# Weight split and normalising moved from GpSimd to VectorE in an attention kernel

## The chip, the cores and the metric

The kernel runs on one core of one Trainium2 chip. The metric is the device time of one execution in microseconds: 1740.73 us as the median of three runs (1736.27 to 1740.93). TensorE is called PE here, VectorE DVE, ScalarE ACT, GpSimd POOL and SyncE SP, as in the profile.

## What is computed

One transformer block with adaptive layer norm: attention over 4 batches of 1024 tokens with 128 features and 16 heads of 64, and then a mixture of four small experts. The change is in the attention part, which is this:

```python
h = _layernorm(x, axis=-1) * (1 + ca) + sa
qkv = X @ W_qkv + b_qkv                      # X is h
Q, K, V = jnp.split(qkv, 3, axis=-1)         # per head
scores = jnp.einsum('bhqd,bhkd->bhqk', Q, K) / np.sqrt(DK).astype(np.float32)
attn = jax.nn.softmax(scores, axis=-1)
out = jnp.einsum('bhqk,bhkv->bhqv', attn, V)
return out @ W_fc + b_fc
x = x + ga * attention
```

Everything is float32.

## The kernel before

The attention stage works through 32 head pairs (4 batches by 8 pairs of heads). Every engine has its own hand-written program, and the engines meet in semaphores. `run_pairs` unrolls bodies 0 and 1, then loops over bodies 2 to 29 two at a time, and unrolls bodies 30 and 31. A body `pair(n, u)` has eight steps, `d` = 0 to 7. A pair has two halves (`ch`) of 512 queries, and each half has eight blocks of keys, so a step handles two blocks: steps 0 to 3 belong to half 0, steps 4 to 7 to half 1.

The main flow of a step:

- PE computes two groups of plain scores for the pair after this one (`maxima`, into `ps_mx`), DVE takes their negated row maxima (`reduce_max`, two reductions a group). PE may write the next group only when DVE has reduced the last one (`mx_red`), since `ps_mx` has room for one group. The order on PE is: first group, the scores of two key blocks, second group, then the products with V of the step before, then one more unit of other work.
- PE computes the exact scores of two key blocks, with keys and queries split into a high and a low part (`scores`); ACT takes their exponentials (`exponentials`, into `PR`); PE multiplies them with V (`times_v`).
- POOL adds the exponentials of a half up, seven additions of 128x1024 (into `ACC`), each as soon as its exponential is there.

Beside this run the chores of other pairs, one to a step (the table `LATE`): projections of K, Q and V for the next pair, and the output projection (`fc`) of the last one. Two of the chores are what the change is about:

- `split_w(m, u)`: the projections of Q and K need the weights of pair `m` as a high part and a low part. ACT makes the high part `Whi` (in its step 6 for pair n+2), and then the low part `Wlo` = `Wraw` - `Whi` is computed in two instructions of 128x128, one for each head.
- `normalise(m, ch)`: the sums of a half go from PE through ACT and by DMA into a narrow layout, DVE inverts them (`invert`, when the table `RECIP` says), and by two more DMAs on SP's queue they come back spread over all partitions into `SUM`. Then `O` = `O` * `SUM`, one instruction of 128x512. PE's `fc` unit of the same pair waits for it (`o_norm`), at the end of step 3 for half 0 and of step 7 for half 1.

All operands of these two are in SBUF. Before the change both stand in POOL's program, between the additions: the normalising behind addition 3 of a half, the split behind addition 5 of half 1. For the very last pair DVE already has its own copy of the normalising in `last`. Where body 1 runs, DVE also has six one-time operations on the gate rows (`gate_rows`, L745 to L755), and in the setup stage DVE normalises tokens (L278) while POOL subtracts high parts (L186).

Of the kernel before, what the change touches and what calls it, by code (L numbers as in the profile page):

```python
# [22 lines left out]
F32 = mybir.dt.float32  # L23
F32R = mybir.dt.float32r
ACT = mybir.ActivationFunctionType
ALU = mybir.AluOpType
# [303 lines left out]
def attention_stage(nc, g):  # L330
# [7 lines left out]
    with ExitStack() as ctx:  # L338
# [6 lines left out]
        def sem(name):  # L345
# [11 lines left out]
        Wraw = sb("Wraw", [P, 2, 2, 3, 64])  # L357
        Whi = sb("Whi", [P, 2, 2, 64], F32R)
        Wlo = sb("Wlo", [P, 2, 2, 64], F32R)
# [3 lines left out]
        SUM = sb("SUM", [P, 2, 512])  # L363
        R8 = sb("R8", [P, 8])
        O = sb("O", [P, 2, 512])
# [13 lines left out]
        s_init, s_gb, s_mask = sem("a_init"), sem("a_gate_rows"), sem("a_mask")  # L379
# [10 lines left out]
        added, sums_8, recip_row, recip_in = sem("added"), sem("sums_8"), sem("recip_row"), sem("recip_in")  # L390
# [3 lines left out]

        LATE = {0: ("k", 1, 0), 1: ("k", 1, 1), 2: ("q", 1, 0), 3: ("fc", -1, 0), 4: ("q", 1, 1), 5: ("v", 1, 0),
                6: ("v", 1, 1), 7: ("fc", -1, 1)}
        RECIP = {0: 0, 4: 1}
        LAST_ON_POOL = 6

        def has(n):  # L400
            return not isinstance(n, int) or 0 <= n < NP
# [109 lines left out]
        @block.gpsimd  # L511
        def _(pool):
            G = nc.gpsimd

            def split_w(m, u):
                pool.wait_ge(w_hi, m + 1)
                for h in range(2):
                    last = G.tensor_tensor(Wlo[:, :, h, :], Wraw[:, u, h, 0:2, :], Whi[:, :, h, :].bitcast(F32), ALU.subtract)
                last.then_inc(w_lo, 1)

            def normalise(m, ch):
                pool.wait_ge(recip_in, 32 * (2 * m + ch + 1))
                pool.wait_ge(o_copied, 2 * m + ch + 1)
                G.tensor_tensor(O[:, ch, :], O[:, ch, :], SUM[:, ch, :], ALU.mult).then_inc(o_norm, 1)  # L524

            def first():
                split_w(0, 0)
                G.memset(one_r[:, :].bitcast(F32), 1.0).then_inc(s_init, 1)
                G.memset(NM[:, :, :, :].bitcast(F32), 0.0).then_inc(s_init, 1)
                G.memset(mask[:, :, :], 1.0).then_inc(s_mask, 1)  # L530
                pool.wait_ge(s_mask, 1)

                for h in range(2):
                    G.affine_select(out=mask[half(h), :, :], in_=mask[half(h), :, :], compare_op=ALU.is_equal, fill=0.0,
                                    base=0, pattern=[[-1, 4], [0, P]], channel_multiplier=1).then_inc(s_mask, 1)
                pool.wait_ge(s_mask, 3)
                split_w(1, 1)

            def pair(n, u):
                for ch in range(2):  # L540
                    chunk = 2 * n + ch
                    wait(pool, sums_mm, chunk - 1)
                    for t in range(1, LAST_ON_POOL if isinstance(n, int) and chunk == 2 * NP - 1 else 8):
                        pool.wait_ge(exp_done, 16 * n + 8 * ch + t + 1)
                        a = PR[:, 0, :, :] if t == 1 else ACC[:, ch, :, :]
                        if t > 1:
                            pool.wait_ge(added, 7 * chunk + t - 1)
                        G.tensor_tensor(ACC[:, ch, :, :], a, PR[:, t, :, :], ALU.add).then_inc(added, 1)  # L548
                        if t == 3 and has(n - 1):
                            normalise(n - 1, ch)  # L550
                        if t == 5 and ch == 1 and has(n + 2):
                            split_w(n + 2, u)

            run(pool, pair, first)

        @block.scalar
# [86 lines left out]
        def _(dve):  # L643
            D = nc.vector

            def reduce_max(m, u, ch, i, kc, count):

                if i == 0 and kc == 0:
                    wait(dve, mx_both, 2 * m + ch - 1)
                for h in range(2):  # L650
                    dve.wait_ge(mx_done, 2 * count + h + 1)
                    D.tensor_reduce(NMH[:, ch, h, i, kc:kc + 1], ps_mx[:, h, :], AX, ALU.max, negate=True).then_inc(mx_red, 1)  # L652
                if i == 3 and kc == 1:
                    dve.wait_ge(mx_red, 2 * count + 2)
                    wait(dve, rows_t, 2 * m + ch - 1)
                    D.tensor_reduce(NM[:, ch, :, 0:4], NMH[:, ch, :, :, :], AX, ALU.min).then_inc(mx_both, 1)

            def mask_rows(m, ch):
                dve.wait_ge(rows_t, 2 * m + ch + 1)
                wait(dve, scored, 16 * m + 8 * ch - 8)  # L660
                rows = ps_mx[:, 0, 0:P].unsqueeze(1).to_broadcast([P, 4, P])
                D.tensor_tensor(BQ[:, ch, :].rearrange("p (i q) -> p i q", i=4), rows, mask[:, :, :], ALU.mult).then_inc(neg_rows, 1)  # L662
# [32 lines left out]
            def invert(m, ch):  # L695

                dve.wait_ge(sums_8, 32 * (2 * m + ch + 1))
                D.reciprocal(R8[:, :], R8[:, :]).then_inc(recip, 1)

            def normalise(m, ch):  # L700

                dve.wait_ge(recip_in, 32 * (2 * m + ch + 1))
                dve.wait_ge(o_copied, 2 * m + ch + 1)
                D.tensor_tensor(O[:, ch, :], O[:, ch, :], SUM[:, ch, :], ALU.mult).then_inc(o_norm, 1)

            def first():
                dve.wait_ge(s_init, 2)
                early_part("k", 0, 0, 0)
                late_part("k", 0, 0, 0)
                early_part("k", 0, 0, 1)  # L710
                late_part("k", 0, 0, 1)
                early_part("q", 0, 0, 0)
                for k in range(9):
                    reduce_max(*group(0, 0, k), k)
                    if k == 1:
                        early_part("q", 0, 0, 1)
                dve.wait_ge(s_mask, 3)
                mask_rows(0, 0)

            def pair(n, u):  # L720
                for d in range(8):
                    if d % 4 == 0 and (d or has(n - 1)):
                        mask_rows(n, d // 4)
                    k = 2 * d + 9
                    if has(group(n, u, k)[0]):
                        reduce_max(*group(n, u, k), 16 * n + k)
                    x = late_at(n, u, d - 1)
                    if x:
                        early_part(*x)
                    if has(group(n, u, k + 1)[0]):  # L730
                        reduce_max(*group(n, u, k + 1), 16 * n + k + 1)
                    if x:
                        late_part(*x)
                    if d in RECIP and has(n - 1):
                        invert(n - 1, RECIP[d])
                    if isinstance(n, int) and n == 1 and d < 6:
                        gate_rows(d)

# [852 lines left out]
```

## Time and profile before

| what | value |
|---|---|
| median of three runs | 1740.73 us |
| the profiled execution | 1740.93 us |
| its span, first to last instruction | 1739.2 us |
| PE busy | 1602.2 us (92%) |
| DVE busy | 1100.3 us (63%) |
| ACT busy | 928.0 us (53%) |
| POOL busy | 1230.6 us (71%) |
| mean granted PE clock | 0.966 |

The attention stage takes from about 40 to 1513 us of the span. Times are microseconds from the start of the span. In a row of the timeline the columns are: start, duration, engine, line of the kernel, operation, output<-inputs, shapes, number of instructions run together, and in brackets how long the engine had been idle before and who ended the wait. In a table by stretch each engine has its busy time and its number of instructions; PEclk is the share of full speed that the clock was granted, where 1.00 is 2.4 GHz and 0.50 is 1.2 GHz. PEld is PE's weight load, which overlaps with its matmuls.

### The profile page before, as it was taken

How to read it: one execution, taken by the hardware profiler on the slowest of the kernel's cores; microseconds unless marked ns; L12 is line 12 of the kernel's file. 1: busy time of each engine (PE TensorE's matmuls, PEld its weight loads, DVE VectorE, ACT ScalarE, POOL GpSimd, SP SyncE). 2: the span in 40 equal slices, each digit the busy share in tenths (PEclk: the TensorE clock that was granted, in tenths of full speed). 3: DMA queues.
4: the chain of work that ended last, by engine and by line, in shares of the span. 5: the costliest groups of instructions: out<-in, count | busy, mean ns of one | idle time of the engine just before them, and what ended most of it. 6: DMA issues, size and time to landing. Idle time of an engine off the chain costs nothing. (4 is left out here: it accounts for less than half of the span.)

```text
span 1739.2 us, 29611 instructions
## 1 busy us (share of the span) xinstructions
PE 1602.2 (92%) x8907; PEld 852.4 (49%) x8907; DVE 1100.3 (63%) x2465; ACT 928.0 (53%) x1369; POOL 1230.6 (71%) x643
## 2 busy tenths in 40 slices
PE   3699999999999999999999999999999999656996
PEld 2344444444444444444444444444444444244886
DVE  6467666666666666666666666666666665387887
ACT  3354555555555555555555555555555554226874
POOL 3177888888888888888888888888888888420134
PEclk8599999999999999999999999999999999768999
DMA  2000000010001100000100010100111000300101
GB/s 88 23 24 20 27 25 29 31 31 31 31 31 31 31 31 31 31 31 31 31 31 28 27 31 30 31 31 31 30 31 31 31 26 15 92 0 25 39 30 31
DMA packets 60738, 54.41 MB, mean 31 GB/s; under 512 B 23677, under 2 KB 46746, under 8 KB 60698
## 3 DMA queue, kind: packets, MB, share of 16 engines
q1 hardware_dynamic: 60544, 53.90, 10.1%
q8 instruction: 19, 0.31, 0.1%
q14 instruction: 21, 0.17, 0.0%
q10 hardware_dynamic: 154, 0.03, 0.0%
HBM read 31.35 MB, written 2.36 MB: 19 GB/s over the span
## 5 line engine op out<-in xcount | busy, mean ns | idle before, releaser
L548 POOL TENSOR_TENSOR ACC<-ACC,PR 128x1024 f32<-128x1024 f32 x382 | 907.6, 2376 | 138.2 <-ACT PR L615 118.9
L652 DVE TENSOR_REDUCE NMH<-ps_mx 128x1 f32<-128x512 f32 x1024 | 659.3, 686 | 410.0 <-PE ps_mx L828 409.9
L615 ACT ACTIVATE PR<-ps_s 128x1024 f32<-128x1024 f32 x512 | 502.6, 1020 | 208.4 <-PE ps_s L852 207.9
L863 PE MATMUL ps_o<-PR,V 128*64 128x512 f32 x2048 | 495.9, 605 | 0.0
L828 PE MATMUL ps_mx<-KH,QH 64*128 64x512 f32 x1024 | 253.2, 489 | 21.2 <-DVE NMH L652 11.7
L548 POOL TENSOR_TENSOR ACC<-PR 128x1024 f32<-128x1024 f32 x64 | 151.9, 2373 | 129.2 <-ACT PR L615 129.2
L863 PEld LDWEIGHTS ps_o<-PR,V 128*64 128x64 f32 x2048 | 124.1, 136 | 217.2 <-issue 164.8
L849 PE MATMUL ps_s<-QH,DL 64*128 64x512 f32 x1024 | 203.3, 390 | 0.0
L828 PEld LDWEIGHTS ps_mx<-KH,QH 64*128 64x128 f32 x1024 | 98.0, 185 | 209.2 <-issue 90.8
L846 PE MATMUL ps_s<-QH,DH 64*128 64x512 f32 x768 | 152.2, 391 | 0.0
L852 PE MATMUL ps_s<-QL,DH 64*128 64x512 f32 x768 | 152.1, 391 | 0.0
L662 DVE TENSOR_TENSOR BQ<-ps_mx,mask 128x512 fp32r<-128x512 f32 x64 | 44.2, 691 | 105.0 <-PE ps_mx L811 105.0
L849 PEld LDWEIGHTS ps_s<-QH,DL 64*128 64x128 f32 x1024 | 97.7, 185 | 21.8
L582 ACT ACTIVATE V<-ps_w 128x512 f32<-128x512 f32 x64 | 38.3, 599 | 128.5 <-PE ps_w L792 128.5
L595 ACT ACTIVATE SUM<-ps_mx 128x512 f32<-128x512 f32 x64 | 38.2, 597 | 128.0 <-PE ps_mx L805 128.0
L1288 POOL TENSOR_TENSOR e_c<-e_o,e_mv 128x512 f32<-128x512 f32 x7 | 7.3, 1042 | 125.1 <-DVE e_rs L1442 125.1
L792 PEld LDWEIGHTS ps_w<-Wraw,hcur 128*128 128x128 f32 x512 | 63.6, 195 | 51.2 <-issue 51.2
L784 PEld LDWEIGHTS ps_w<-hT_hi,Whi 128*128 128x128 f32 x128 | 24.2, 189 | 129.9 <-issue 89.0
L784 PE MATMUL ps_w<-hT_hi,Whi 128*128 (+1 forms) x128 | 64.9, 507 | 23.3 <-DVE DL L693 15.3
L574 ACT ACTIVATE Kraw<-ps_w,bias 128x512 f32<-128x512 f32 x64 | 44.1, 690 | 76.6 <-PE ps_w L786 76.6
L852 PEld LDWEIGHTS ps_s<-QL,DH 64*128 64x128 f32 x768 | 72.8, 184 | 16.3
L524 POOL TENSOR_TENSOR O<-O,SUM 128x512 f32<-128x512 f32 x62 | 79.4, 1281 | 0.0
(196 smaller groups left out, 2016.6 us busy)
## 6 DMA issues: line engine op xcount, KB each, us to landing
hcur<-hT SPq DMA_DIRECT2D x32, 512.0 KB, 3.3
SUM<-recip_rows SPq DMA_DIRECT2D x128, 128.0 KB, 2.8
Wraw<-in_L_attn_W_qkv SPq DMA_DIRECT2D x32, 192.0 KB, 2.9
x<-in_L_attn_X SPq DMA_DIRECT2D x4, 512.0 KB, 5.4
Wfc<-in_L_attn_W_fc SPq DMA_DIRECT2D x32, 64.0 KB, 1.8
R<-SUM SPq DMA_DIRECT2D x128, 2.0 KB, 1.8
hT<-in_L_attn_X SPq DMA_DIRECT2D x4, 512.0 KB, 6.6
out<-e_res SPq DMA_DIRECT2D x7, 256.0 KB, 2.3
```

The costliest lines, as they stand in the source:

```text
L524: G.tensor_tensor(O[:, ch, :], O[:, ch, :], SUM[:, ch, :], ALU.mult).then_inc(o_norm, 1)
L548: G.tensor_tensor(ACC[:, ch, :, :], a, PR[:, t, :, :], ALU.add).then_inc(added, 1)
L615: A.activation(PR[:, t, :, :], ps_s[:, t % 2, :, :], ACT.Exp, scale=SCALE).then_inc(exp_done, 1)
L652: D.tensor_reduce(NMH[:, ch, h, i, kc:kc + 1], ps_mx[:, h, :], AX, ALU.max, negate=True).then_inc(mx_red, 1)
L662: D.tensor_tensor(BQ[:, ch, :].rearrange("p (i q) -> p i q", i=4), rows, mask[:, :, :], ALU.mult).then_inc(neg_rows, 1)
L784: T.matmul(ps_w[:, :], wh, hi, start=True, stop=False)
L792: last = T.matmul(ps_w[:, i * P:(i + 1) * P], hcur[:, t * P:(t + 1) * P], Wraw[:, u, :, 2, :], start=True, stop=True)
L828: T.matmul(ps_mx[:, h, :], QH[half(h), u, q:q + P], KH[half(h), u, kc * 512:(kc + 1) * 512], start=True, stop=True).then_inc(mx_done, 1)
L846: T.matmul(ps_s[:, t % 2, h, :], hi[half(h), u, k], QH[half(h), u, q], start=False, stop=False, skip_group_check=True)
L849: T.matmul(ps_s[:, t % 2, h, :], DL[half(h), u, k], QH[half(h), u, q], start=False, stop=False, skip_group_check=True)
L852: last = T.matmul(ps_s[:, t % 2, h, :], hi[half(h), u, k], QL[half(h), u, q], start=False, stop=True, skip_group_check=True)
L863: last = T.matmul(ps_o[half(h), :], V[:, u, t, half(h)], PR[:, t, h, :], start=(t == 0), stop=(t == 7))
```

## The change

Both chores move from POOL's program into DVE's. `normalise` existed there already and is now called for all pairs; `split_w` is moved. The table `NORM` puts the normalising of the pair before behind both groups of steps 2 and 6. The split for pair n+2 comes directly behind it in step 6, and for pairs 0 and 1 it stands in `first`. `invert` moves from the end of steps 0 and 4 to the start of steps 1 and 5, which is the same place in the row of instructions except in body 1.

```diff
-        RECIP = {0: 0, 4: 1}
+        RECIP = {1: (-1, 0), 5: (-1, 1)}
+        NORM = {2: (-1, 0), 6: (-1, 1)}
         LAST_ON_POOL = 6
...
         def _(pool):
-            def split_w(m, u):
-                pool.wait_ge(w_hi, m + 1)
-                for h in range(2):
-                    last = G.tensor_tensor(Wlo[:, :, h, :], Wraw[:, u, h, 0:2, :], Whi[:, :, h, :].bitcast(F32), ALU.subtract)
-                last.then_inc(w_lo, 1)
-
-            def normalise(m, ch):
-                pool.wait_ge(recip_in, 32 * (2 * m + ch + 1))
-                pool.wait_ge(o_copied, 2 * m + ch + 1)
-                G.tensor_tensor(O[:, ch, :], O[:, ch, :], SUM[:, ch, :], ALU.mult).then_inc(o_norm, 1)
-
             def first():
-                split_w(0, 0)
...
-                pool.wait_ge(s_mask, 3)
-                split_w(1, 1)
...
-                        if t == 3 and has(n - 1):
-                            normalise(n - 1, ch)
-                        if t == 5 and ch == 1 and has(n + 2):
-                            split_w(n + 2, u)
...
         def _(dve):
+            def split_w(m, u):
+                dve.wait_ge(w_hi, m + 1)
+                for h in range(2):
+                    last = D.tensor_tensor(Wlo[:, :, h, :], Wraw[:, u, h, 0:2, :], Whi[:, :, h, :].bitcast(F32), ALU.subtract)
+                last.then_inc(w_lo, 1)
...
             def first():
+                split_w(0, 0)
                 dve.wait_ge(s_init, 2)
...
                 mask_rows(0, 0)
+                split_w(1, 1)
...
             def pair(n, u):
...
+                    if d in RECIP and has(n + RECIP[d][0]):
+                        invert(n + RECIP[d][0], RECIP[d][1])
...
-                    if d in RECIP and has(n - 1):
-                        invert(n - 1, RECIP[d])
+                    if d in NORM and has(n + NORM[d][0]):
+                        normalise(n + NORM[d][0], NORM[d][1])
+                    if d == 6 and has(n + 2):
+                        split_w(n + 2, u)
```

What now stands in a row on DVE, in the second half of body 1 (steps 5 to 7; the reductions L652 are L641 in the changed kernel, `QL` is the low part of the queries, `mod_rep` a gate row). Before:

```order
 L674 SCALAR_TENSOR_TENSOR QL<-ps_w,bias,QH 128x512
 L652 TENSOR_REDUCE NMH<-ps_mx 128x1 x2
 L755 TENSOR_TENSOR mod_rep<-mod_rep,on_rep 128x512
 L652 TENSOR_REDUCE NMH<-ps_mx 128x1 x6
 L656 TENSOR_REDUCE NM<-NMH 128x2x4
```

The six reductions are the two groups of step 6 and the first of step 7. And in the changed kernel, the same place:

```order
 L663 SCALAR_TENSOR_TENSOR QL<-ps_w,bias,QH 128x512
 L641 TENSOR_REDUCE NMH<-ps_mx 128x1 x2
 L750 TENSOR_TENSOR mod_rep<-mod_rep,on_rep 128x512
 L641 TENSOR_REDUCE NMH<-ps_mx 128x1 x4
 L693 TENSOR_TENSOR O<-O,SUM 128x512
 L632 TENSOR_TENSOR Wlo<-Wraw,Whi 128x2x64 x2
 L641 TENSOR_REDUCE NMH<-ps_mx 128x1 x2
 L645 TENSOR_REDUCE NM<-NMH 128x2x4
```

The normalising and the two halves of the split now stand between the last reductions of step 6 and the first of step 7. In the looped bodies the place is the same, without the gate row.

On POOL, in bodies 0 and 1, before (`ACC` is the running sum of a half, L548 its additions):

```order
 L548 TENSOR_TENSOR ACC<-PR 128x1024
 L548 TENSOR_TENSOR ACC<-ACC,PR 128x1024 x4
 L518 TENSOR_TENSOR Wlo<-Wraw,Whi 128x2x64 x2
 L548 TENSOR_TENSOR ACC<-ACC,PR 128x1024 x2
 L548 TENSOR_TENSOR ACC<-PR 128x1024
 L548 TENSOR_TENSOR ACC<-ACC,PR 128x1024 x2
 L524 TENSOR_TENSOR O<-O,SUM 128x512
 L548 TENSOR_TENSOR ACC<-ACC,PR 128x1024 x4
```

And in the changed kernel:

```order
 L523 AFFINE_SELECT mask<-mask 64x512 x2
 L535 TENSOR_TENSOR ACC<-PR 128x1024
 L535 TENSOR_TENSOR ACC<-ACC,PR 128x1024 x6
```

POOL has only the seven additions of each half left.

## Rows read from the trace of the kernel before

**Rows 1.** Busy time by stretch, middle of the attention stage: us and instructions.

```profile
600.00:646.00 46.00, 45.39 (x252) 22.03 (x250) 28.72 (x50) 25.80 (x36) 36.93 (x19) 1.00 0.11 34
```

**Rows 2.** Waits of PE: for whom, us in total, times, longest.

```profile
PE ps_w L784 <- POOL Wlo L518: 4.7, 1, 4.7
```

**Rows 3.** Timeline of DVE, step 6 into step 7 of a looped body.

```profile
606.14 1.29 DVE L652 TENSOR_REDUCE NMH<-ps_mx 128x1 f32<-128x512 f32 x2 [0.59 <-PE ps_mx L828]
609.53 1.29 DVE L652 TENSOR_REDUCE NMH<-ps_mx 128x1 f32<-128x512 f32 x2 [2.10 <-PE ps_mx L828]
```

**Rows 4.** Timeline of PE, the group behind that reduction.

```profile
610.87 0.50 PE L828 MATMUL ps_mx<-KH,QH 64*128 64x512 f32 x2
```

**Rows 5.** Timelines of body 1, single instructions of DVE, POOL and PE.

```profile
144.59 0.68 DVE L751 SCALAR_TENSOR_TENSOR mod_rep<-mod_rep 128x512 f32<-128x512 f32 x1
144.75 2.73 POOL L548 TENSOR_TENSOR ACC<-ACC,PR 128x1024 f32<-128x1024 f32 x1
...
150.73 2.38 POOL L548 TENSOR_TENSOR ACC<-PR 128x1024 f32<-128x1024 f32 x1 [3.25 <-ACT PR L615]
151.02 2.63 DVE L753 TENSOR_TENSOR mod_rep<-mod_rep,on_rep 128x512 f32<-128x512 f32 x1
...
155.00 0.50 PE L828 MATMUL ps_mx<-KH,QH 64*128 64x512 f32 x2 [0.72 <-DVE NMH L652]
```

**Rows 6.** Timeline of DVE at the end of the attention stage.

```profile
1496.94 2.55 DVE L764 TENSOR_TENSOR ACC<-ACC,PR 128x1024 f32<-128x1024 f32 x2 [0.60 <-POOL ACC L548]
1501.14 0.69 DVE L704 TENSOR_TENSOR O<-O,SUM 128x512 f32<-128x512 f32 x1 [1.65 <-DMA SUM<-recip_rows]
```

**Rows 7.** Timeline of POOL, same stretch as rows 3.

```profile
600.91 2.35 POOL L548 TENSOR_TENSOR ACC<-ACC,PR 128x1024 f32<-128x1024 f32 x1 [1.85 <-ACT PR L615]
...
605.68 1.27 POOL L524 TENSOR_TENSOR O<-O,SUM 128x512 f32<-128x512 f32 x1
```

**Rows 8.** Timeline of ACT, same stretch: exponentials and the weights' high part.

```profile
599.70 1.03 ACT L615 ACTIVATE PR<-ps_s 128x1024 f32<-128x1024 f32 x1 [0.44 <-PE ps_s L852]
...
604.98 1.03 ACT L615 ACTIVATE PR<-ps_s 128x1024 f32<-128x1024 f32 x1 [0.55 <-PE ps_s L852]
...
606.99 0.51 ACT L566 ACTIVATE Whi<-Wraw 128x128 fp32r<-128x128 f32 x2
...
610.23 1.03 ACT L615 ACTIVATE PR<-ps_s 128x1024 f32<-128x1024 f32 x1 [0.53 <-PE ps_s L852]
```

**Rows 9.** Timelines of DVE and POOL in the setup stage, two places.

```profile
28.84 1.38 DVE L278 TENSOR_SCALAR xn<-x,mv,rs 128x128 f32 x1
28.88 1.26 POOL L186 TENSOR_TENSOR hT_lo<-hT,hT_hi  x1
...
33.97 0.34 DVE L278 TENSOR_SCALAR xn<-x,mv,rs 128x128 f32<-128x128 f32 x1
34.10 1.33 POOL L186 TENSOR_TENSOR hT_lo<-hT,hT_hi  x1
```

**Rows 10.** Timelines of DVE and ACT, step 2 into step 3, looped body.

```profile
629.94 0.68 DVE L693 TENSOR_TENSOR DL<-ps_w,DH 128x512 fp32r<-128x512 f32 x1
632.10 0.69 DVE L652 TENSOR_REDUCE NMH<-ps_mx 128x1 f32<-128x512 f32 x1 [1.48 <-PE ps_mx L828]
...
627.70 1.01 ACT L615 ACTIVATE PR<-ps_s 128x1024 f32<-128x1024 f32 x1
```

**Rows 11.** Busy time by stretch around and behind the end of attention.

```profile
1502.40:1505.80 3.40, 1.14 (x2) 0.00 (x0) 0.77 (x2) 0.00 (x0) 0.00 (x0) 0.50 0.05 2
1546.80:1550.10 3.30, 3.30 (x17) 3.30 (x16) 2.52 (x9) 1.75 (x3) 1.26 (x1) 0.50 0.00 0
```

**Rows 12.** Timeline of PE at the end of the attention stage.

```profile
1499.60 1.08 PE L805 MATMUL ps_mx<-ACC,ones 128*64 128x512 f32 x4 [2.23 <-issue]
1501.89 1.65 PE L798 MATMUL ps_w<-O,Wfc 128*128 128x512 f32 x2 [1.21 <-DVE O L704]
```

**Rows 13.** Timeline of POOL, the first weight split.

```profile
42.65 0.86 POOL L518 TENSOR_TENSOR Wlo<-Wraw,Whi 128x128 fp32r<-128x128 f32 x2 [3.60 <-ACT Whi L566]
```

## The prediction, made before the changed kernel ran

> **What bounds the kernel now.** I read the busy table by stretch first. In a stretch in the middle of the attention stage TensorE (PE) is busy 45.39 of 46 us at the full granted clock [rows 1]. So this stage runs at PE's pace, and a microsecond matters only if PE stands still for it. I then read the waits: of POOL's work, PE waited directly for one piece that counts, the first weight split, 4.7 us at the stage's start [rows 2]. Taking work off POOL cannot bring much, then.
>
> Next comes the timeline of one step of a head pair, engine by engine, because the change adds work to VectorE (DVE). Here the coupling is tight. DVE takes the row maxima of one group (two reductions, 1.29 us together) [rows 3], and PE may compute the next group only when both are done. The reductions that begin at 609.53 end at 610.82, and PE starts the next group at 610.87 [rows 3, 4]. So whatever delays them beyond 609.53 stops PE by the same amount. Two groups are due every 5.3 us or so, and a long free stretch of DVE, 2.10 us, lies before that very reduction [rows 3]. The change puts work into it.
>
> **What the two moved operations meet.** Both have two inputs in SBUF; DVE's other regular operations in this stage have one input in PSUM, or only one tensor input. Head pair 1 shows what two SBUF inputs cost beside POOL. L753 on DVE, 128x512, lasted 2.63 us (151.02 to 153.65) while POOL's addition ran from 150.73 to 153.11: it ended 0.54 us behind POOL's end [rows 5]. The same kind of operation without POOL lasts 0.69 us, and that is the normalising itself [rows 6]. So DVE stood blocked until POOL's addition had ended. PE then waited 0.72 us for the reduction behind it [rows 5]. In the other direction, POOL's addition at 144.75 took 2.73 us instead of 2.38, because L751 had started at 144.59 [rows 5]. The Trainium skill (SBUF — State Buffer, "Who interferes with whom") has this as a rule: a VectorE instruction with two SBUF inputs and a GpSimd instruction that reads SBUF exclude each other, and the later one blocks fully. By that rule, the trace agrees: 153.65 against 153.11.
>
> **The change part by part, in the steady pair (about 600 to 612).**
> Step 6 of a pair is the costly place. The normalising of POOL at 605.68 (1.27 us) goes away [rows 7].
> 1. POOL is free at 605.7. Its next addition needs exponential 4 of its half, which ends at 604.98+1.03 = 606.01 [rows 8]. POOL starts 0.18 behind such an end (600.91 against 599.70+1.03 [rows 7, 8]), so at 606.2, and ends at 608.55 (2.38 us).
> 2. DVE reaches the normalising after the reductions at 606.14+1.29 = 607.4 [rows 3]. It is blocked until 608.55 and ends 0.54 later, at 609.1.
> 3. POOL's next addition waits for that and ends near 609.1+2.2 = 611.3 (for the 2.2: 147.48, the end of the addition of 2.73 us, less 145.27, the end of L751) [rows 5].
> 4. DVE's first half of the weight split comes directly behind the normalising; its input is ready, since ACT finished at 606.99+0.51 = 607.5 [rows 8]. POOL asked before it, so it is blocked until 611.3. It has a quarter of the columns, so I give it 0.54/4 = 0.14: 611.45.
> 5. POOL's next addition needs exponential 6, which ends at 610.23+1.03 = 611.26 [rows 8]; POOL could start near 611.45. DVE's second half starts at about 611.4, since consecutive DVE operations overlap a little. This is a race. Setup shows both endings. At 28.88 POOL's operation came 0.04 us behind the start of a DVE operation and still went first: it took 1.26 us, and the DVE operation 1.38. At 34.10 it came 0.13 behind the start of such a DVE operation, and DVE went first: 0.34 us [rows 9]. Here the distance is about 0.05, nearest to the first case, so I let POOL win: the second half is blocked until about 613.85 and ends at 614.0.
> 6. The reductions due at 609.53 begin at 613.9, end at 615.2, and PE goes on at 615.25 instead of 610.87: **4.35 us** [rows 3, 4]. Everything behind that on PE (values, sums, projection, the next pair's first scores) moves by the same amount.
> Bodies 1 to 29 have both operations: 29 x 4.35 = 126 us. Body 0 has only the split: first half blocked to about 608.55, second to about 611.0, reductions 1.5 late: 1.5 us. Bodies 30 and 31 have only the normalising, which ends at 609.1, in time.
>
> Step 2 also gets a normalising, behind the operation at 629.94+0.68 = 630.6. POOL's addition there starts behind exponential 4 (627.70+1.01) at about 628.9 and ends at 631.25; the normalising ends at 631.8, and the next reduction is due at 632.10 [rows 10]. Hidden by 0.3 us; if that cover goes (POOL 0.3 us later), each further tenth costs PE a tenth. In body 1 this step already has a blocked operation of its own, so I add 2 us there. The reciprocals keep their place between reductions in all but body 1. The results go back through SP's queue, which the change leaves alone; PE's projection at the end of steps 3 and 7 finds normalised rows several us ahead either way.
>
> **The clock** is the second cost of such gaps. Near the stage's end PE idled 2.23 and then 1.21 us, and behind it the granted clock stands at 0.50, the lower level (1.2 GHz) [rows 11, 12]. A single gap of 4.35 us is longer than those two together, so I expect the clock to fall in most pairs. The shortest low stretches are like the one at 1546.80: 3.30 us with PE busy throughout [rows 11]. At half speed such a stretch does 1.65 us of work, so it costs 1.65. Bounds: 0 (no fall) and 3.3 (two such stretches). I take one: 29 x 1.65 = 48 us.
>
> **Ends.** At the start DVE makes the first split. On POOL it took 0.86 us before PE could begin [rows 13]; DVE takes 0.3 to 0.7, bounded by a quarter of a 0.69 operation twice and by PE's two halves unoverlapped: I take -0.4 (0 to -0.6). At the end DVE waited 0.60 us for POOL's last addition [rows 6], which now comes earlier since two normalisings are gone: -0.6; beyond this DVE's own work in front sets the time, so no more is to be had.
>
> **Sum**, against the profiled execution (1740.93 us, span 1739.2, median of runs 1740.73, the same within 0.2): 1740.9 + 126 + 48 + 1.5 + 2 - 0.4 - 0.6 = **1917 us**, 10% slower.
>
> **Rivals.**
> A. DVE wins the race. The second half goes at 611.4, the reductions begin at about 611.65, PE waits 2.1 us a pair: 29 x 2.1 = 61, clock between 0 and 1.65 a pair, say 24 in all, ends and body 0 and 1 another 2.5: **1829 us** (1805 to 1855). For it: 0.05 us is all that decides. Against: the ending at 28.88. In the Trainium skill (SBUF — State Buffer, "Who interferes with whom") whoever issues first goes first; taken literally that is rival A, since DVE's second half starts first, and the operations at 28.84 and 28.88 speak against so literal a reading.
> B. Nothing of it reaches PE; this is the case on the other side. The three DVE operations go through together once POOL's running addition has ended: 608.55+0.54+0.14+0.14 plus starting costs is about 609.5, just before the reduction at 609.53. It hinges on POOL's waiting addition not getting in between the normalising and the first half. Then only the ends remain: 1740.9-1.0 = **1740 us**. For it: the length of the free stretch. Against: in setup POOL does get in between consecutive DVE operations [rows 9].
> C. The clock stays low longer than one stretch a gap, or the step-2 normalising misses its cover too: 29 x 3.3 = 96 in place of 48, or 30 x up to 2 us more: **1965 us** or somewhat above.
> D. The relief of POOL pays by more than 0.3%. PE's direct waits for POOL come to 4.7 us [rows 2], of which 3.8 are ACT's and the DMA's; I see no source for 5 us.
>
> **Chances.** Forecast 0.52, A 0.22, B 0.12, C 0.12, D 0.02. The range that leaves out B, D and the far end of C is 1800 to 1965; the forecast's own is 1870 to 1950. 0.3% (about 5 us) is what a measurement of this kernel can tell. Faster by more 0.03, within it 0.09 (most of B), slower 0.88.
>
> **What would show it.** Right: DVE's operation at L693 (normalising) with a mean near 1.5 us (1.3 in step 2, 1.8 in step 6) and L632 (split) near 2.5 (rival A: near 1.4) where unblocked it would be 0.2 to 0.3; reductions behind the split with no idle time before them; PE waiting once a pair about 4.3 us for L641's result; 2.1 us would be rival A. From the second group's reductions of step 6 to the first group's of step 7, now 606.14 to 609.53 or 3.4 us, it is then about 7.7 us; every other step keeps its length, but for those behind the gap that run at the lower clock. The granted clock in the attention slices is 0.9 or so instead of 1.0. Wrong: L632 near 0.3 us and the period unchanged (B), or the step-2 half longer too (C). POOL's additions will be partly 2.7 us instead of 2.38, at no cost of their own.

## The result, and the profile of the changed kernel

| | before | after |
|---|---|---|
| median | 1738.85 us (4 runs, 1736.27 to 1740.93) | 1833.35 us (4 runs, 1829.98 to 1837.22) |
| ratio | | 1.0545, 95% interval 1.0515 to 1.0574 |
| profiled span | 1739.2 us | 1831.9 us |
| mean granted clock of TensorE | 0.966 | 0.948 |
| PE's direct waits for DVE's reductions | 11.7 us, 10 times | 70.7 us, 38 times |

The change costs 94.5 us, 5.4%. The sign and the place were as forecast, but the forecast itself, 1917 us, is 84 us too high, and the time lies outside the forecast's own 1870 to 1950. It lies in the full range, 1800 to 1965, only because that range takes in rival A. And rival A is what happened; I had given it 0.22 and 1829 us: at the last of three meetings with POOL, DVE was let through. Ratios here leave out runs that are more than 1.5% above the fastest of the same kernel; there is one such run, of e12_gap8 below, at 1897.55 us, which its median keeps.

The page of the changed kernel (line engine operation, tiles, xcount | busy, mean ns of one | idle before it and what ended it; first the busy times):

```profile
PE 1636.5 (89%) x8907; PEld 857.5 (47%) x8907; DVE 1263.3 (69%) x2591; ACT 927.8 (51%) x1369; POOL 1152.6 (63%) x517
...
L823 PE MATMUL ps_mx<-KH,QH 64*128 64x512 f32 x1024 | 255.3, 493 | 80.9 <-DVE NMH L641 70.7
...
L693 DVE TENSOR_TENSOR O<-O,SUM 128x512 f32<-128x512 f32 x64 | 95.7, 1495 | 11.6 <-DMA SUM<-recip_rows 11.6
...
L632 DVE TENSOR_TENSOR Wlo<-Wraw,Whi 128x128 fp32r<-128x128 f32 x64 | 79.8, 1286 | 3.4 <-ACT Whi L549 3.3
```

The shortest and longest durations say more than the means do (ns, minimum/median/maximum, first and last start):

```profile
L632 DVE TENSOR_TENSOR Wlo<-Wraw,Whi x64: 276/284/2479, 42.7 to 1505.0; 128x128 fp32r<-128x128 f32 x64
...
L693 DVE TENSOR_TENSOR O<-O,SUM x64: 691/1647/2761, 138.5 to 1603.0; 128x512 f32<-128x512 f32 x64
```

A normalising is nearly always blocked in part: 1647 ns in the middle, against 691 when nothing is in the way. Of the splits one half of each pair is blocked for its whole wait (up to 2479 ns), and the other is not (0.28 us). Had POOL won the last meeting, the median would stand where it does in e10 below, at 2332.

Now the steady pair, in the step that the prediction worked through. Timelines of DVE, POOL and PE, start us, us, in brackets the idle time before and who ended it:

```profile
638.84 1.29 DVE L641 TENSOR_REDUCE NMH<-ps_mx 128x1 f32<-128x512 f32 x2 [0.59 <-PE ps_mx L823]
640.04 1.71 DVE L693 TENSOR_TENSOR O<-O,SUM 128x512 f32<-128x512 f32 x1
...
641.68 2.48 DVE L632 TENSOR_TENSOR Wlo<-Wraw,Whi 128x128 fp32r<-128x128 f32 x1
...
644.08 0.28 DVE L632 TENSOR_TENSOR Wlo<-Wraw,Whi 128x128 fp32r<-128x128 f32 x1
644.28 1.27 DVE L641 TENSOR_REDUCE NMH<-ps_mx 128x1 f32<-128x512 f32 x2
...
638.85 2.36 POOL L535 TENSOR_TENSOR ACC<-ACC,PR 128x1024 f32<-128x1024 f32 x1 [0.42 <-ACT PR L598]
...
641.28 2.72 POOL L535 TENSOR_TENSOR ACC<-ACC,PR 128x1024 f32<-128x1024 f32 x1
...
644.11 2.46 POOL L535 TENSOR_TENSOR ACC<-ACC,PR 128x1024 f32<-128x1024 f32 x1
...
645.61 0.51 PE L823 MATMUL ps_mx<-KH,QH 64*128 64x512 f32 x2 [2.04 <-DVE NMH L641]
```

Read it as turns. The normalising, started at 640.04, ends at 641.75, 0.54 us behind the end of POOL's addition (638.85+2.36 = 641.21). POOL's next addition, started at 641.28, has asked before the first half of the split, which starts at 641.68; it takes 2.72 us and ends at 644.00. The first half ends at 644.16. Then both engines ask again, DVE at 644.08 and POOL at 644.11, and this time DVE goes at once (0.28 us) and POOL is held up by less than 0.1 us. The reductions begin at 644.28. From reductions to reductions it is 5.44 us, where it was 3.4 [rows 3], and PE stands still for 2.04 us.

The stretches behind such a gap, and the bulk of the stage (us, busy us of PE, PEld, DVE, ACT, POOL with counts, granted clock, DMA share, GB/s):

```profile
646.30:649.50 3.20, 3.20 (x9) 0.76 (x9) 1.14 (x2) 0.00 (x0) 2.60 (x2) 0.50 0.00 0
200.00:1500.00 1300.00, 1228.78 (x6587) 591.80 (x6589) 884.60 (x1385) 662.86 (x925) 923.37 (x382) 0.97 0.09 28
```

TensorE falls to its lower level (0.50, 1.2 GHz) right behind the gap at 643.6 to 645.6 and stays there with full work in front of it. In the bodies that have both operations this happens 21 times, for 3.4 us each. The two parts of the loss are thus visible: 70.7-11.7 = 59.0 us of waiting, and 21 x 3.4/2 = 36 us of low clock. Together 95 of 94.5 us. The 70.7 us stand in the page above; the row of the kernel before is (us in total, times, longest):

```profile
PE ps_mx L828 <- DVE NMH L652: 11.7, 10, 2.0
```

### The profile page after: what moved, and what is told of

Same layout as the page of the kernel before. It is cut to its first block and busy times, and to the rows that moved or that the text cites. A ratio compares the mean times of both kernels' runs of the same rounds, so it can differ in the third digit from the quotient of the medians.

```text
span 1831.9 us, 29554 instructions
## 1 busy us (share of the span) xinstructions
PE 1636.5 (89%) x8907; PEld 857.5 (47%) x8907; DVE 1263.3 (69%) x2591; ACT 927.8 (51%) x1369; POOL 1152.6 (63%) x517
## 3 DMA queue, kind: packets, MB, share of 16 engines
HBM read 31.35 MB, written 2.36 MB: 18 GB/s over the span
## 5 line engine op out<-in xcount | busy, mean ns | idle before, releaser
L535 POOL TENSOR_TENSOR ACC<-ACC,PR 128x1024 f32<-128x1024 f32 x382 | 928.8, 2431 | 174.3 <-ACT PR L598 151.8
L641 DVE TENSOR_REDUCE NMH<-ps_mx 128x1 f32<-128x512 f32 x1024 | 658.6, 684 | 313.7 <-PE ps_mx L823 313.6
L858 PE MATMUL ps_o<-PR,V 128*64 128x512 f32 x2048 | 526.2, 637 | 0.0
L823 PE MATMUL ps_mx<-KH,QH 64*128 64x512 f32 x1024 | 255.3, 493 | 80.9 <-DVE NMH L641 70.7
L858 PEld LDWEIGHTS ps_o<-PR,V 128*64 128x64 f32 x2048 | 129.3, 141 | 230.6 <-issue 185.7
L693 DVE TENSOR_TENSOR O<-O,SUM 128x512 f32<-128x512 f32 x64 | 95.7, 1495 | 11.6 <-DMA SUM<-recip_rows 11.6
L632 DVE TENSOR_TENSOR Wlo<-Wraw,Whi 128x128 fp32r<-128x128 f32 x64 | 79.8, 1286 | 3.4 <-ACT Whi L549 3.3
```

Source lines behind the costliest of these rows:

```text
L632: last = D.tensor_tensor(Wlo[:, :, h, :], Wraw[:, u, h, 0:2, :], Whi[:, :, h, :].bitcast(F32), ALU.subtract)
L823: T.matmul(ps_mx[:, h, :], QH[half(h), u, q:q + P], KH[half(h), u, kc * 512:(kc + 1) * 512], start=True, stop=True).then_inc(mx_done, 1)
L858: last = T.matmul(ps_o[half(h), :], V[:, u, t, half(h)], PR[:, t, h, :], start=(t == 0), stop=(t == 7))
```

## Experiments

The theory: a DVE operation with two SBUF inputs and POOL's addition exclude each other, and whichever asks first has the next turn. With the normalising and the split in one free stretch, DVE waits for two turns of POOL, because POOL's next addition already stands waiting when the normalising is through, ahead of the split. Rivals: the added DVE work as such is too much for the stretch; the cost hangs on one of the two operations; the new order on SP's and POOL's queues matters; the clock has its own cause.

**One of the two alone.** e1_norm_only gives the split back to POOL, e2_split_only the normalising:

```diff
# e1_norm_only
 pool:  for t ...:  + if t == 5 and ch == 1 and has(n + 2): split_w(n + 2, u)
 dve:               - if d == 6 and has(n + 2): split_w(n + 2, u)
# e2_split_only
 pool:  for t ...:  + if t == 3 and has(n - 1): normalise(n - 1, ch)
 dve:               - if d in NORM and has(n + NORM[d][0]): normalise(...)
```

> Only the normalising is on DVE; the weight split is back on POOL as in the kernel before. Theory 1 (exclusion between a DVE operation with two SBUF inputs and POOL's additions, in a chain of three): the normalising of step 6 waits for one addition and ends about 1.75 us after it was reached, inside DVE's free 2.1 us, and nothing reaches PE. Time 1740 (1737 to 1744, the extra from body 1), PE's granted clock 1.00 through attention, L693 (or its line) still 1.2 and 1.7 us long. Rival (plain load: each DVE instruction moved costs PE its share): the normalising is the longer of the two, so more than half of the 95 us should be here, about 1790.

> Only the weight split is on DVE; the normalising is back on POOL. Theory 1: DVE reaches the first half at step 6 while POOL adds; it waits to the end of that addition, which is about 0.25 us before the reductions are due. Then the second half and POOL's next addition start within some 0.03 us of each other. If DVE goes first the reductions are at most 0.1 us late and the time is 1740 to 1745; if POOL goes first the second half waits 2.3 us more, PE stands about 2.3 us a pair and the time is 1830 to 1850. Nothing between. Rival (plain load): about 0.5 us of DVE work in a free stretch of 2.1 us, 1740.

Measured: e1 1739.78 us, ratio to the kernel before 1.0007 (0.9992 to 1.0022); e2 1741.23 us, 1.0004 (0.9987 to 1.0022). Each alone costs less than 4 us, which is within the noise. DVE in e1, in the same step:

```profile
742.10 1.72 DVE L698 TENSOR_TENSOR O<-O,SUM 128x512 f32<-128x512 f32 x1
744.28 1.29 DVE L646 TENSOR_REDUCE NMH<-ps_mx 128x1 f32<-128x512 f32 x2 [0.46 <-PE ps_mx L824]
```

And in e2, DVE and POOL:

```profile
740.30 1.90 DVE L639 TENSOR_TENSOR Wlo<-Wraw,Whi 128x128 fp32r<-128x128 f32 x1
...
742.12 0.28 DVE L639 TENSOR_TENSOR Wlo<-Wraw,Whi 128x128 fp32r<-128x128 f32 x1
742.32 1.28 DVE L648 TENSOR_REDUCE NMH<-ps_mx 128x1 f32<-128x512 f32 x2
...
742.12 2.52 POOL L540 TENSOR_TENSOR ACC<-ACC,PR 128x1024 f32<-128x1024 f32 x1
```

The blocking is all there: 1.72 us for an operation that takes 0.69 alone, 1.90 for one that takes 0.28. But in each run only one operation is blocked, and that one fits into the free stretch. In e1 0.46 us is left. In e2 nothing is left (no idle time before the reductions), and PE's waits for them are 11.8 us in all, as before. So the cost is a chain of turns, not a sum of two prices: 0 + 0 is 94 here.

**The split where POOL is idle.** e3_split_step0 keeps both operations on DVE, but puts the split into step 0 of the next body, behind the addition to attnT:

```diff
+ if d == 0 and has(n - 1) and has(n + 1):
+     split_w(n + 1, 1 - u)
...
- if d == 6 and has(n + 2):
-     split_w(n + 2, u)
```

> As the changed kernel, but the split for a pair stands in step 0 of the next body, behind the projection's addition to attnT, where POOL is between two halves and idle. Theory 1: both halves take 0.28 us, the wait of PE in step 7 goes, the granted clock stays 1.00, and the reductions behind the split are about 0.1 us late: 1742 (1738 to 1748). Rival (plain load): DVE has as much to do as in the changed kernel, at a place where its free stretch is only 0.3 us and not 2.1, so it should be slower than the changed kernel: 1840 or more.

Measured: 1740.09 us, ratio 1.0017 (1.0003 to 1.0030). DVE and POOL there:

```profile
751.74 0.49 DVE L632 TENSOR_TENSOR Wlo<-Wraw,Whi 128x128 fp32r<-128x128 f32 x2
...
752.92 2.37 POOL L535 TENSOR_TENSOR ACC<-PR 128x1024 f32<-128x1024 f32 x1 [2.74 <-ACT PR L598]
```

POOL waits there for a new half's second exponential, 2.74 us, and both halves of the split take 0.49 us together. DVE does exactly the same work as in the changed kernel, and the 94 us are gone but for some 3 us (the interval allows 0.5 to 5). That refutes "too much work for DVE".

**POOL's reads taken away.** e6_small_adds lets POOL add only 8 of 512 columns, so most of the softmax's row sums is left out (`ACC` is filled with ones once, at the start):

```diff
- G.tensor_tensor(ACC[:, ch, :, :], a, PR[:, t, :, :], ALU.add).then_inc(added, 1)
+ G.tensor_tensor(ACC[:, ch, :, 0:8], a, PR[:, t, :, 0:8], ALU.add).then_inc(added, 1)
```

> As the changed kernel, but POOL's additions cover 8 of 512 columns of each head, so the row sums are left out for the rest and the output is not the reference's; DVE, ACT and PE have all their work. Theory 1: POOL hardly reads SBUF any more, both halves of the split take 0.28 us and the normalising 0.69, PE does not wait in step 7: 1739 (1735 to 1743). Rival (plain load of DVE, or a late input such as the inverted sums or the weights' high part): as the changed kernel, 1833.

Measured: 1734.25 us, ratio 0.9985 (0.9971 to 0.9999). DVE in step 6, at the changed kernel's order:

```profile
783.15 0.68 DVE L696 TENSOR_TENSOR O<-O,SUM 128x512 f32<-128x512 f32 x1
783.75 0.49 DVE L635 TENSOR_TENSOR Wlo<-Wraw,Whi 128x128 fp32r<-128x128 f32 x2
785.33 1.29 DVE L644 TENSOR_REDUCE NMH<-ps_mx 128x1 f32<-128x512 f32 x2 [1.09 <-PE ps_mx L826]
```

Without POOL's long reads all three operations take 1.1 us, and 1.09 us stays free. Order, waits and queues are those of the changed kernel, so none of them costs anything here. The run also bounds what any relief of POOL could bring: about 4 us.

**The order of the two.** e9_swapped runs the split before the normalising.

```diff
- if d in NORM ...: normalise(...)
  if d == 6 and has(n + 2): split_w(n + 2, u)
+ if d in NORM ...: normalise(...)
```

> As the changed kernel, with the split in front of the normalising in step 6. Theory 1 counts turns, not work: the first half waits for one addition, the second goes with it (0.28), POOL's waiting addition goes, and the normalising waits for that one: the last DVE operation ends about 611.75 in the time of rows 3, PE waits about 2.2 us a pair, 1835 to 1842, and the long one of the split halves is 1.2 us and the normalising of step 6 near 2.8. If the loss came from the split being behind something (its input, its place), it would fall to 1740.

Measured: 1833.47 us, ratio 1.0551 (1.0521 to 1.0582), the same as the changed kernel's 1833.35.

```profile
784.23 1.35 DVE L632 TENSOR_TENSOR Wlo<-Wraw,Whi 128x128 fp32r<-128x128 f32 x2
785.51 2.87 DVE L693 TENSOR_TENSOR O<-O,SUM 128x512 f32<-128x512 f32 x1
788.30 1.27 DVE L641 TENSOR_REDUCE NMH<-ps_mx 128x1 f32<-128x512 f32 x2
```

Here the normalising is the one blocked for a full turn. The price is set by POOL's turns, not by which operation stands in them.

**The clock's share.** e5_filler puts eight matmuls, whose result nobody reads, into step 7 ahead of the group that PE waits for, so that TensorE does not stand still there:

```diff
+ if d == 7 and has(n + 2):
+     pe.wait_ge(v_copied, 2 * n + 4)
+     for i in range(8):
+         T.matmul(ps_w[:, :], ident_r[:, :], g.hT_hi[:, 0:512], start=True, stop=True)
```

> As the changed kernel, with eight matmuls of 512 columns into a free bank in step 7, in front of the group for which PE waits; they do no useful work and last about 1.9 us, as long as PE now stands still. Theory: the stretches at the lower granted clock (24 in attention, 3.4 us each, which at half speed cost 24 x 1.7 = 41 us) come from PE standing still and go away, while the wait for DVE stays the same: clock 1.00 through attention, time about 1792 (1785 to 1800). Rival (the clock costs little, since PE waits for others in those stretches anyway; the whole 95 us are the waits): no gain, 1830 to 1840.

Measured: 1798.60 us, ratio 1.0350 (1.0322 to 1.0377). PE in that step, and the stage as a whole:

```profile
772.20 2.11 PE L907 MATMUL ps_w<-hT_hi,ident_r 128*128 128x512 f32 x8
774.34 0.50 PE L823 MATMUL ps_mx<-KH,QH 64*128 64x512 f32 x2
...
200.00:1500.00 1300.00, 1282.89 (x6982) 639.07 (x6980) 910.38 (x1424) 680.87 (x950) 952.20 (x392) 1.00 0.09 29
```

With more work on the busiest engine the kernel is 34.8 us faster than the changed kernel: the granted clock is back at 1.00. What is left over the kernel before, 1798.6-1738.2 = 60.4 us, is the filler, 30 times some 2 us. It ends within 0.1 us of the reductions for which PE had waited, so in 29 pairs it stands in the place of the wait; in body 0 there was no such wait, and its 2 us come on top. That measures the clock's part apart from the waits: 35 us, or about 37 without the filler of body 0, and for the waits about 58. It is no cure, as the 60 us remain.

**The race.** The prediction had POOL win the third meeting. Five runs move the second half of the split against POOL's addition, by what stands between the halves (each has only the line marked with its name):

```diff
  for h in range(2):
+     if h == 1:
+         D.memset(scrap[:, 0:1], 0.0); D.memset(scrap[:, 1:2], 0.0)         # e4_race
+         D.memset(scrap[:, :], 0.0)                      # [128, 256]       # e7_later_half
+         D.tensor_reduce(scrap[:, 0:2], Wraw[:, u, 0, 0:2, :], AX, ALU.max)   # e10_gap128
+         D.tensor_reduce(scrap6[:, :, :], Wraw[:, u, :, :, :], AX, ALU.max)   # e11_gap384
+         D.tensor_reduce(scrap[:, 0:1], Wraw[:, u, 0, 0, 0:8], AX, ALU.max)   # e12_gap8
      last = D.tensor_tensor(Wlo[:, :, h, :], ..., ALU.subtract)
```

e8_one_input instead makes the second half an operation with one SBUF input; the low part of every second head's weights is left out by it:

```diff
- last = D.tensor_tensor(Wlo[:, :, 1, :], Wraw[...], Whi[:, :, 1, :].bitcast(F32), ALU.subtract)
+ last = D.tensor_scalar(Wlo[:, :, 1, :], Whi[:, :, 1, :].bitcast(F32), 0.0, 0.0, ALU.mult, ALU.add)
```

> As the changed kernel, with two memsets of one column on DVE between the two halves of the split, so that the second half starts about 0.15 us later and POOL's addition, which now starts 0.03 to 0.04 us behind it, starts first. Theory 1 with the race as I described it: the second half is blocked for a whole addition (2.4 us instead of 0.28), PE waits 4.3 us instead of 2.0 a pair: 29 x 2.3 = 67 us more, and 0 to 40 us more for the clock: 1900 to 1945. If the order of starts does not decide (DVE is let in first in any case), nothing changes but the memsets: 1836 to 1840.

> As the changed kernel, with one memset of 128x256 on DVE between the two halves of the split (the memsets of one column, tried before, moved the second half by 0.01 us only). It should move the second half some 0.3 us behind the start of POOL's addition. If the order of starts decides, the second half is now blocked for a whole addition (about 2.3 us long instead of 0.28), PE waits 4.3 to 4.5 us a pair: 29 x 2.3 = 67 us more, and between 0 and 40 more for the clock: 1895 to 1940. If DVE is let in first whatever the order, only the memset counts: 0.3 x 29 = 9 us, 1842.

> As the changed kernel, but the second half of the split is a tensor_scalar with one input (high part times zero), the kind of the setup rows on which the prediction's race rested; the low part of the weights of every second head is left out, so the output is not the reference's. If the kind of the DVE operation decides the race at 0.03 us, this one loses it as in setup and the time is as in the run with the memset, 1895 to 1940. If the kind does not matter it is as the changed kernel, 1833; if a one-input operation of this shape does not exclude POOL at all, also 1833, and POOL's addition behind it is then 2.37 us long and not 2.45.

> As the changed kernel, with a reduction over 128 elements of one SBUF tensor between the two halves (about 0.2 us of DVE, an operation that does not exclude POOL: the maxima's reductions keep their 0.69 us beside POOL). The second half starts some 0.2 us behind POOL's addition. In the swapped order an operation that started 0.19 us behind POOL's was blocked, so I expect it here: second half 2.3 us, PE waits 4.3 us a pair, 1895 to 1940. If back-to-back DVE operations pass as a block (as with the memset), it is 1840.

> The same with 384 elements (about 0.5 us of DVE) between the halves: the second half starts some 0.5 us behind POOL's addition, far outside any race. Theory of exclusion: second half about 2.1 us long, PE waits about 4.4 us a pair, 1895 to 1940, with the granted clock lower than the 0.95 of the changed kernel. If the exclusion is not what held the operations back, 0.5 x 29 = 15 us more than the changed kernel, 1848.

> As the run with the reduction over 128 elements, but over 8, which should put the start of the second half 0.03 to 0.10 us behind the start of POOL's addition (0.03 before it in the changed kernel, 0.16 behind with 128). If the order of starts decides literally, POOL goes first and the time is about 1934. If DVE is let in as long as it starts within about 0.1 us, the time is 1833 to 1838.

| | us | ratio (95%) | PE's waits for the reductions |
|---|---|---|---|
| e4_race | 1833.63 | 1.0556 (1.0525 to 1.0588) | 71.8 us |
| e7_later_half | 1832.88 | 1.0541 (1.0513 to 1.0569) | 77.5 us |
| e8_one_input | 1834.62 | 1.0563 (1.0532 to 1.0594) | 69.3 us |
| e12_gap8 | 1880.95 | 1.0790 (1.0727 to 1.0854) | 103.4 us |
| e10_gap128 | 1934.67 | 1.1130 (1.1088 to 1.1171) | 137.9 us |
| e11_gap384 | 1933.21 | 1.1113 (1.1078 to 1.1149) | 138.2 us |

e4 tells nothing: the two small memsets moved the second half by only some 0.01 us. e10 is the forecast made real. Its operation over 128 elements takes 0.27 us and puts the second half 0.16 us behind POOL's start. DVE, POOL and PE, and PE's waits for the reductions:

```profile
829.71 2.48 DVE L635 TENSOR_TENSOR Wlo<-Wraw,Whi 128x128 fp32r<-128x128 f32 x1
832.12 0.27 DVE L634 TENSOR_REDUCE scrap<-Wraw 128x2 f32<-128x128 f32 x1
832.31 2.32 DVE L635 TENSOR_TENSOR Wlo<-Wraw,Whi 128x128 fp32r<-128x128 f32 x1
834.56 1.27 DVE L644 TENSOR_REDUCE NMH<-ps_mx 128x1 f32<-128x512 f32 x2
...
832.15 2.34 POOL L536 TENSOR_TENSOR ACC<-ACC,PR 128x1024 f32<-128x1024 f32 x1
...
835.89 0.79 PE L826 MATMUL ps_mx<-KH,QH 64*128 64x512 f32 x2 [4.27 <-DVE NMH L644]
...
PE ps_mx L826 <- DVE NMH L644: 137.9, 40, 4.4
```

0.27 us of DVE work, 8 us over 29 pairs, make the kernel 101 us slower than the changed one. PE waits 4.27 us a pair, and 137.9-11.7 = 126.2 us in all, against the 126 that the prediction had for this ending. (That they agree to the last microsecond is chance: the 29 gaps themselves are 29 x 4.27 = 124 us, and some 2 us are small waits elsewhere.) The rest, 1934.67-1737.28-126.2 = 71 us, is the clock. The windows around that gap show it: the clock falls while PE still stands still, and is low for some 5 us of work behind it.

```profile
833.40:834.20 0.80, 0.00 (x0) 0.00 (x0) 0.80 (x1) 0.00 (x0) 0.80 (x1) 0.92 0.00 0
834.20:835.80 1.60, 0.00 (x0) 0.00 (x0) 1.60 (x3) 0.00 (x0) 1.52 (x2) 0.50 0.00 0
...
836.60:839.80 3.20, 3.20 (x10) 1.00 (x10) 1.29 (x2) 0.00 (x0) 0.31 (x1) 0.50 0.00 0
839.80:840.60 0.80, 0.80 (x4) 0.24 (x2) 0.00 (x0) 0.00 (x0) 0.00 (x0) 0.50 0.00 0
```

e11, with a longer operation between, costs the same as e10: once POOL has the turn, it does not matter how late DVE asks. e12 asks a few hundredths later than the changed kernel and so finds the point at which it tips. Two of its bodies, DVE and POOL; in the first DVE comes through, in the second POOL does:

```profile
508.70 0.28 DVE L635 TENSOR_TENSOR Wlo<-Wraw,Whi 128x128 fp32r<-128x128 f32 x1
...
508.68 2.51 POOL L536 TENSOR_TENSOR ACC<-ACC,PR 128x1024 f32<-128x1024 f32 x1
...
703.88 2.45 DVE L635 TENSOR_TENSOR Wlo<-Wraw,Whi 128x128 fp32r<-128x128 f32 x1
...
703.84 2.34 POOL L536 TENSOR_TENSOR ACC<-ACC,PR 128x1024 f32<-128x1024 f32 x1
```

Of the 29 bodies DVE won 15: in 14 it had started 0.02 or 0.03 us behind POOL (508.70, 556.94 and 655.60 among them), in body 1 ahead of it. It lost 14, always 0.04 to 0.06 us behind (703.88 and 605.20 among them). PE's waits say the same: they are (103.4-70.7)/2.3 = 14 pairs' worth above the changed kernel's. The three runs in e12's ratio lie between 1868.71 and 1883.65 us, a spread of 15 us where the other kernels have 10 at most, and the fourth lies at 1897.55. The number of lost pairs seems to change from run to run; only one run has a trace, so that is not shown.

e8's second half has one SBUF input, took 0.21 us, and won as well. Two of its bodies, DVE and POOL:

```profile
691.26 0.21 DVE L632 TENSOR_SCALAR Wlo<-Whi 128x128 fp32r<-128x128 f32 x1
...
691.27 2.41 POOL L535 TENSOR_TENSOR ACC<-ACC,PR 128x1024 f32<-128x1024 f32 x1
...
787.56 0.21 DVE L632 TENSOR_SCALAR Wlo<-Whi 128x128 fp32r<-128x128 f32 x1
...
787.61 2.37 POOL L535 TENSOR_TENSOR ACC<-ACC,PR 128x1024 f32<-128x1024 f32 x1
```

The expectation took an addition of 2.37 us as the sign that the two do not exclude each other. The rows say otherwise: where POOL goes first, in e10, the same addition takes 2.34 us, and in e8 it is the longer, the earlier it started. In both bodies it ends 2.21 us behind the end of the DVE operation (693.68 and 691.47, 789.98 and 787.77), and in bodies 2 to 29 of e8 as in those of the changed kernel it is 2.20 to 2.22 us. So POOL was held up here too, only for less time, as the DVE operation is shorter. DVE had started 0.01 to 0.05 us ahead in these bodies. In setup POOL won against such a lead and an operation with one tensor input [rows 9]; one input alone is thus not what made it win.

e7 does not fit so simply. Its second half started 0.24 us behind POOL's addition and still was not blocked, while POOL's addition took 2.67 us:

```profile
791.13 0.27 DVE L634 MEMSET scrap<- 128x256 f32 x1
791.32 0.22 DVE L635 TENSOR_TENSOR Wlo<-Wraw,Whi 128x128 fp32r<-128x128 f32 x1
...
791.08 2.67 POOL L536 TENSOR_TENSOR ACC<-ACC,PR 128x1024 f32<-128x1024 f32 x1
```

By the margin of e12 this DVE operation should have lost. A memset between the halves seems to hold POOL off until the second half is through, where a reduction of the same length (e10) does not. Why is open. I have no run that tells apart what it holds.

## Why the prediction came out as it did

- **What bounds the kernel**: right. PE's pace, and the reductions of step 7 as the only place at which DVE is late. e3 confirms it: the same work at another place costs 5 us at most.
- **Steps 1 to 4** (the normalising blocked, POOL's next addition let in, the first half blocked for its whole length): right to about 0.1 us. I had 0.54 us from POOL's end to the end of the normalising and 2.2 us from there to the end of the next addition; they are 0.54 and 2.25 (641.75 to 644.00). I gave the first half 0.14 us behind POOL's end; it was 0.16.
- **Step 5, the race: wrong.** This is the step that failed. I decided it by the setup stage, where POOL went first although it started 0.04 us later [rows 9]. That row is about another DVE operation, with one tensor input, and with another history on both engines. In the changed kernel DVE started 0.03 us ahead (644.08 against 644.11) and won, and so it did in all 29 bodies, with a lead of 0.02 to 0.04 us in bodies 2 to 29. In setup a lead of 0.04 us was not enough, so the distance is not what tells the two cases apart. Nor is it the one input, as e8 shows; whether another part of the operation's kind or the history does is open. For this pair of operations DVE wins even up to 0.03 us behind (e12). The rule of the Trainium skill (SBUF — State Buffer, "Who interferes with whom"), that whoever issues first goes first, was the better guide here: it agrees with the trace at 644.08, and with e10 at 0.16 us behind; e12 shows that as starts are recorded it holds to within some 0.03 us. I called it too literal a reading, and that was the wrong weighing. e7's 0.24 us is against it, though.
- **Step 6**: with step 5 went its size. 2.04 us a pair instead of 4.35, and 59 us in all instead of 126. The arithmetic behind it was sound: when e10 made POOL win, it was 4.27 us a pair.
- **The clock**: the mechanism was right, both sizes were not. Rival A had 24 us for it, measured are 36 (21 low stretches of 3.4 us) and 35 to 37 (e5): a gap of 2 us already lets the clock fall in 21 of 29 pairs, about three in four; I had taken about half. For gaps of 4.3 us the forecast had 48, and e10 had 71: the low stretch is not one of 3.3 us at full work, but longer, about 5 us of work, and it came behind each of the 29 gaps in e10's trace. There my bounds (0 to 96) held, the value taken did not.
- **Step 2's cover**: right. The normalising was to be hidden with 0.3 us to spare. The row of the changed kernel has 0.32:

```profile
618.65 1.24 DVE L693 TENSOR_TENSOR O<-O,SUM 128x512 f32<-128x512 f32 x1
620.21 1.29 DVE L641 TENSOR_REDUCE NMH<-ps_mx 128x1 f32<-128x512 f32 x2 [0.32 <-PE ps_mx L823]
```

- **The ends**: at the start -0.3 us instead of -0.4: PE's first use of the split waits 4.4 us for DVE where it waited 4.7 for POOL [rows 2]. At the end, DVE's last addition has no wait for POOL in front of it any more, where it had 0.60 us [rows 6]. The 2 us for body 1 were too much: one of its waits grew, from 1.05 to 1.53 us, the others by 0.1 at most. The 1.5 us for body 0 had no counterpart: POOL's addition came behind the second half there, and PE's waits did not grow.
- **Rival B** (all three operations through together) fell as the prediction had said: POOL does get in between, at 641.28. **C** fell with step 5; e10, where POOL wins, came out at 1934.67 us, inside the forecast's own 1870 to 1950. **D**: 4 us is all that relief of POOL can bring (e6), and e1 and e3 show nothing of it.

The signs named for rival A hold: PE waits 2.04 us (2.1 named), the split's mean is 1.29 us (1286 ns, near 1.4 named), the normalising's is 1.5 us (1.5). The period from reductions to reductions is 5.4 us, not the 7.7 of the forecast.

Since two readings of one race lay 90 us apart and the rows bore out neither for this pair of operations, 0.52 against 0.22 was too firm. The honest statement was a time of either 1830 or 1920.

## What to carry to other kernels

- Count turns, not durations. Where two engines exclude each other, one that stands waiting goes in between two operations of the other, and three short operations in a row (0.69, 0.28 and 0.28 us) cost a free stretch of 2.1 us and another 2.0 with it. Put such operations one to a stretch, or where the other engine waits for data: e3 does the same work for 5 us at most.
- When a forecast hangs on a few hundredths of a microsecond, say so and give both times about even chances; an ending read off for another kind of operation does not decide it. A kernel that sits on such an edge is fragile as well: 0.15 to 0.27 us of harmless DVE work made this one 48 to 101 us slower.
- A short stand-still of TensorE can be paid twice. Here 59 us of waiting brought another 36 us of low clock.

## What the runs showed of the hardware

- A DVE operation with two SBUF inputs ends 0.54 us (128x512) or 0.16 us (128x128) behind the end of the addition of POOL that blocks it, however early it started. A POOL addition blocked the other way grew from 2.36 to 2.72 us.
- Which of the two goes first: DVE's subtraction against POOL's addition, DVE up to 0.03 us behind is let through, from 0.04 us on it is blocked for the whole addition (2.45 and 2.44 us). With a memset right before it, it is let through at 0.24 us (open).
- An operation with one SBUF input (tensor_scalar, 128x128, with rounding to fp32r) that started 0.01 to 0.05 us ahead of POOL's addition took 0.21 us, and the addition 2.37 to 2.41 us instead of 2.34: it ended 2.20 to 2.22 us behind the DVE operation's end, as it does behind a subtraction that goes first. In setup a tensor_scalar without such rounding started 0.04 us ahead of POOL's subtraction and took 1.38 us [rows 9]. Why that one lost isn't shown.
- Gaps of 2 us once in 48 us let TensorE's clock fall to the lower level (1.2 GHz) behind 21 of 29 of them, for 3.4 us. Gaps of 4.3 us (e10) let it fall behind all 29, already within the gap at 831.6 to 835.9, for 6.8 us in all. Filling the gap with matmuls kept it at 1.00.

No version that does all the work beat the kernel before. The nearest, e1, e2 and e3, are the same within 0.3%.
